# Selective scan on one core: input products from TensorE for two states at a time, C rows spread by DMA, scan loops unrolled

### What does this kernel compute?

```
# u, delta: (L=2048, D=384); A: (D, N); Bm, Cm: (L, N); N = 16, 16, 64
deltaA = exp(delta[..., None] * A)
dBu    = delta[..., None] * Bm[:, None, :] * u[..., None]
h[t]   = deltaA[t] * h[t-1] + dBu[t]              # for each channel and state
y      = einsum('ldn,ln->ld', h, Cm) + u * D
```

### What was edited?

- delta*u is turned (tokens on partitions) once for each chunk and group, by TensorE transposes and ScalarE copies. B is computed a second time with tokens on partitions.
- The product B*delta*u of a pair of states comes from TensorE: ScalarE multiplies the identity with a column of B (128x128, eight times for each pair and chunk), which writes a diagonal matrix with the two states' columns interleaved; a matmul of the turned delta*u with 256 such columns gives 128 tokens of both states in PSUM. VectorE's multiplication is gone.
- The scan takes its decay from SBUF (bf16 stack's room, four slots) and its input from PSUM, at every second element. The unit of work is now one group of one pair of states in one chunk: two scans, one GpSimd multiplication of 128x1024, four matmuls of 256 columns for the input and two of 512 for the sum. There are 576 units, 192 pairs.
- Rows of C are stored to DRAM and come back spread over 128 partitions by one DMA for each pair and chunk, four slots deep.
- VectorE's split of the B and C rows into three bf16 parts, and the DMAs that stacked them, are gone.
- All engines' scan loops are written out. Input matmuls use two pairs of PSUM banks; a unit's sum is issued five units behind its input.

Declarations, semaphores and buffers that only moved are left out of the diff.

```diff
+PAIR = 2
+BLOCK_Q = tuple(NC * n // PAIR for n in BLOCK_N)
+Q0 = (0, BLOCK_Q[0], BLOCK_Q[0] + BLOCK_Q[1], sum(BLOCK_Q))
+SB = CK // P
+A_RING, H_RING, C_RING, D_RING = 4, 6, 4, 3
+A_AHEAD, D_AHEAD, SUM_LAG = 3, 2, 5
+BU_BANKS = (3, 5)
+TURN_BANK = 7
...
+        b_diag = [dtu[:, s, 0:2 * CK].rearrange("p (b t n) -> p b t n", b=SB, n=PAIR) for s in range(D_RING)]
...
-        h_slot = scratch[:, 3 * L // 2:].rearrange("p (s j t) -> p s j t", s=H_SLOTS, j=NJ)
+        h_slot = scratch[:, 0:NJ * L].rearrange("p (s n t) -> p s n t", s=H_RING, n=PAIR)
+        dtu_turned = scratch[:, NJ * L:NJ * L + 2 * SB * DI].rearrange("p (s b d) -> p s b d", s=2, b=SB)
+        a_slot = stack_all[:].rearrange("p a t -> p (a t)").bitcast(F32).rearrange("p (s n t) -> p s n t", s=A_RING, n=PAIR)
+        c_slot = [c_row[:, 0:2, :], c_row[:, 2:4, :], row_stage[:, 0:2, :], row_stage[:, 2:4, :]]
...
-                sp.wait_ge(s_split, NC * (k + 1))
-                for g in range(max(1, 2 * BLOCK_N[k] // 32)):
...
+                n = BLOCK_N[k]
+                for c in range(NC):
+                    sp.wait_ge(s_staged, NC * k + c + 1)
+                    sp.dma_start(c_dram[k][:, ck(c)], row_stage[n:2 * n, c, :]).then_inc(s_c_stored, 16)
+                sp.wait_ge(s_c_stored, 16 * NC * (k + 1))
+                sp.wait_ge(s_dt_x, NJ * NC * (k + 1))
+                for q in range(BLOCK_Q[k]):
+                    c, pair = q // (n // PAIR), q % (n // PAIR)
+                    if q >= C_RING:
+                        sp.wait_ge(s_hc, NJ * (Q0[k] + q - C_RING + 1))
+                    slot = (Q0[k] + q) % C_RING
+                    sp.dma_start(c_slot[slot], c_dram[k][PAIR * pair:PAIR * pair + PAIR, ck(c)].unsqueeze(0).broadcast_to([P, PAIR, CK])
+                                 ).then_inc(s_c_load[slot], 16)
...
+        def unit(k, v):
+            q = v // NJ
+            return Q0[k] * NJ + v, Q0[k] + q, q // (BLOCK_N[k] // PAIR), q % (BLOCK_N[k] // PAIR), v % NJ
+        UNITS = [NJ * q for q in BLOCK_Q]
...
-                for c in range(NC):
-                    base = STEP0[k] + c * n
...
+                for v in range(UNITS[k]):
+                    at, pair_at, c, pair, j = unit(k, v)
+                    if j == 0:
+                        pool.wait_ge(s_carry, pair_at + 1)
+                        pool.wait_ge(s_c_load[pair_at % C_RING], 16 * (pair_at // C_RING + 1))
+                    h = h_slot[:, at % H_RING]
+                    pool.tensor_tensor(h, h, c_slot[pair_at % C_RING], ALU.mult).then_inc(s_hc, 1)
...
-                for c in range(NC):
-                    base = STEP0[k] + c * n
...
+                def decay(v):
+                    at, _, c, pair, j = unit(k, v)
+                    if at >= A_RING:
+                        act.wait_ge(s_scan, PAIR * (at - A_RING + 1))
+                    for i in range(PAIR):
+                        state_n = PAIR * pair + i
+                        act.activation(a_slot[:, at % A_RING, i, :], delta[:, j, ck(c)], ACT.Exp,
+                                       scale=a_sb[k][:, j, state_n:state_n + 1]).then_inc(s_a, 1)
+                def carry(q):
+                    at, pair_at, _, pair, _ = unit(k, NJ * q)
+                    act.wait_ge(s_scan, PAIR * (at + NJ))
+                    half = at % H_RING
+                    act.activation(state[:, :, PAIR * pair:PAIR * pair + PAIR], h_slot[:, half:half + NJ, :, CK - 1],
+                                   ACT.Copy).then_inc(s_carry, 1)
+                def spread_b(q, lo, hi):
+                    at, pair_at, c, pair, _ = unit(k, NJ * q)
+                    if lo == 0:
+                        if pair_at >= D_RING:
+                            act.wait_ge(s_bu, NJ * (pair_at - D_RING + 1))
+                        act.wait_ge(s_bt, NC * k + c + 1)
+                    for item in range(lo, hi):
+                        b, i = item // PAIR, item % PAIR
+                        state_n = PAIR * pair + i
+                        ins = act.activation(b_diag[pair_at % D_RING][:, b, :, i], ident[:], ACT.Copy,
+                                             scale=b_turned[:, SB * c + b, state_n:state_n + 1])
+                    if hi == SB * PAIR:
+                        ins.then_inc(s_b_diag, 1)
+                def take_turned(c, j):
+                    item = NJ * (NC * k + c) + j
+                    act.wait_ge(s_turn, item + 1)
+                    source = bn((5 + j, j)[c] if c < 2 else TURN_BANK).rearrange("p (b d) -> p b d", b=SB)
+                    act.activation(dtu_turned[:, c % 2, :, j * P:(j + 1) * P], source, ACT.Copy).then_inc(s_dtu_turned, 1)
+                for c in range(2):
+                    for j in range(NJ):
+                        take_turned(c, j)
+                for q in range(D_AHEAD):
+                    spread_b(q, 0, SB * PAIR)
+                for v in range(A_AHEAD):
+                    decay(v)
+                cut = (0, 3, 6, SB * PAIR)
+                for v in range(UNITS[k]):
+                    _, _, c, pair, j = unit(k, v)
+                    q = v // NJ
+                    if q and j == 0:
+                        carry(q - 1)
+                    if v + A_AHEAD < UNITS[k]:
+                        decay(v + A_AHEAD)
+                    if q + D_AHEAD < BLOCK_Q[k]:
+                        spread_b(q + D_AHEAD, cut[j], cut[j + 1])
+                    if pair == 1 and 1 <= c < NC - 1:
+                        take_turned(c + 1, j)
+                carry(BLOCK_Q[k] - 1)
...
-                def split(c):
+                def stage_rows(c):
                     dve.wait_ge(s_bc_rows, NC * k + c + 1)
-                    rows = bn(4 + c % 2, G)
-                    link(dve.tensor_copy(parts[0:G, 0, ck(c)], rows))
...
+                    dve.tensor_copy(row_stage[0:G, c, :], bn(4 + c % 2, G)).then_inc(s_staged, 1)
+                    dve.wait_ge(s_bt_in, NC * k + c + 1)
+                    dve.tensor_copy(b_turned[:, SB * c:SB * c + SB, 0:n],
+                                    bank[:, 3, 0:SB * n].rearrange("p (b n) -> p b n", b=SB)).then_inc(s_bt, 1)
...
-                def b_times(s, v, c, fresh=False):
-                    if v == 0:
...
+                for v in range(UNITS[k]):
+                    at, _, c, pair, j = unit(k, v)
+                    b0 = BU_BANKS[at % 2]
+                    bu = bank[:, b0:b0 + 2, :].rearrange("p b (t n) -> p n (b t)", n=PAIR)
+                    dve.wait_ge(s_bu, at + 1)
+                    if at >= H_RING:
+                        dve.wait_ge(s_ysum, at - H_RING + 1)
+                    for i in range(PAIR):
+                        state_n = PAIR * pair + i
+                        dve.wait_ge(s_a, PAIR * at + i + 1)
+                        dve.tensor_tensor_scan(h_slot[:, at % H_RING, i, :], a_slot[:, at % A_RING, i, :], bu[:, i, :],
+                                               state[:, j, state_n:state_n + 1], ALU.mult, ALU.add).then_inc(s_scan, 1)
+                    if c and (pair, j) == (1, 1):
+                        take_y(c - 1)
...
+                    for b in range(SB):
+                        for j in range(NJ):
+                            ins = pe.matmul(bank[:, 3, b * n:(b + 1) * n], u[:, j, c * CK + b * P:c * CK + (b + 1) * P], w_x_sb[k][:, j, 0:n],
+                                            start=j == 0, stop=j == NJ - 1)
+                    ins.then_inc(s_bt_in, 1)
...
-                    def skip():
-                        for j in range(NJ):
...
+                def turn_dtu(c, j):
+                    item = NJ * (NC * k + c) + j
+                    if j == 0:
+                        pe.wait_ge(s_dtu, NC * k + c + 1)
+                    if c >= 2:
+                        pe.wait_ge(s_dtu_turned, item)
+                    for b in range(SB):
+                        ins = pe.transpose(bank[:, (5 + j, j)[c] if c < 2 else TURN_BANK, b * P:(b + 1) * P],
+                                           dtu[:, j, c * CK + b * P:c * CK + (b + 1) * P], ident[:])
+                    ins.then_inc(s_turn, 1)
+                def drive(v):
+                    at, pair_at, c, pair, j = unit(k, v)
+                    if at >= 2:
+                        pe.wait_ge(s_scan, PAIR * (at - 1))
+                    if pair == 0:
+                        pe.wait_ge(s_dtu_turned, NJ * (NC * k + max(c, 1)) + (NJ if c < 2 else j + 1))
+                    pe.wait_ge(s_b_diag, pair_at + 1)
+                    for b in range(SB):
+                        ins = pe.matmul(bank[:, BU_BANKS[at % 2] + b // 2, b % 2 * (P * PAIR):(b % 2 + 1) * (P * PAIR)],
+                                        dtu_turned[:, c % 2, b, j * P:(j + 1) * P],
+                                        b_diag[pair_at % D_RING][:, b].rearrange("p t n -> p (t n)"), start=True, stop=True)
+                    ins.then_inc(s_bu, 1)
+                def add_up(v):
+                    at, _, c, pair, j = unit(k, v)
```

(149 more changed lines are left out.)

36 lines of the change are left out of this document (5 added, 31 removed).

### What did one profiled run look like?

The page is one execution under the profiler, slowest core; times in us unless marked ns, Lnnn a source line. Parts: engine busy times, 40 slices in busy tenths (PEclk is TensorE's granted clock), DMA queues, the critical chain, the costliest instruction groups (busy, mean ns, idle before and its releaser), DMA issues.

```text
span 3461.8 us, 30438 instructions
## 1 busy us (share of the span) xinstructions
PE 2725.0 (79%) x7674; PEld 1007.3 (29%) x7674; DVE 2904.0 (84%) x2874; ACT 1679.7 (49%) x2700; POOL 1461.5 (42%) x457
## 2 busy tenths in 40 slices
PE   5777788677788677777777777777855998999998
PEld 2222232222332222222222222232332322222233
DVE  5799976999957999999999999999673887888721
ACT  2654535555526555555555555555212365666640
POOL 2366650566622666666666666666323000000000
PEclk8788898788898788888888888888866799999999
DMA  2000000000000000000000000000103101000000
GB/s 43 12 0 0 0 0 5 7 0 0 0 0 18 0 0 0 0 0 0 0 0 0 0 0 0 0 0 0 34 0 105 60 9 28 5 10 6 0 1 18
DMA packets 21467, 31.70 MB, mean 9 GB/s; under 512 B 8077, under 2 KB 15248, under 8 KB 21393
## 3 DMA queue, kind: packets, MB, share of 16 engines
q1 hardware_dynamic: 18928, 22.93, 2.4%
q0 software_dynamic: 2464, 7.87, 1.0%
HBM read 17.27 MB, written 11.01 MB: 8 GB/s over the span
## 4 chain that ended last, share of the span: by engine, by line
issue 59%; PE 27%; DVE 6%; ACT 2%; DMA 2%; POOL 1%; SPq 1%; POOLq 1%; ACTq 0%; DVEq 0%
PE bank L1204 5%; PE bank L1233 4%; PE bank L1217 4%; PE bank L1323 2%; PE bank L1105 2%; PE bank L1274 1%; PE bank L1003 1%; DVE region L747 1%; PE bank L1034 1%; POOL scratch L431 1%; DVE region L728 1%; DMA stack<-c_row 1%; PE bank L960 1%; PE bank L1179 1%; PE bank L970 1%
## 5 line engine op out<-in xcount | busy, mean ns | idle before, releaser
L431 POOL TENSOR_TENSOR scratch<-scratch,c_row 128x1536 f32<-128x1536 f32 x384 | 1320.8, 3440 | 694.9 <-ACT state L562 694.6
L793 DVE TENSOR_TENSOR_SCAN scratch<-bank,state,scratch 128x512 f32<-128x512 f32 x1152 | 1390.9, 1260 | 2.0 <-ACT bank L582 2.0
L1073 PE MATMUL bank<-scratch,ident 128*128 128x512 f32 x2304 | 1310.5, 715 | 48.3 <-DVE region L773 40.8
L582 ACT ACTIVATE bank<-region,a 128x512 f32<-128x512 f32 x1152 | 794.9, 690 | 323.0 <-DVE scratch L793 322.3
L1073 PEld LDWEIGHTS bank<-scratch,ident 128*128 128x128 f32 x2304 | 521.6, 227 | 618.4 <-issue 524.9
L785 DVE TENSOR_TENSOR scratch<-region,bank 128x1536 f32<-128x1536 f32 x384 | 662.4, 1725 | 4.2 <-PE bank L1086 4.2
L882 DVE TENSOR_REDUCE max_part<-bank 128x1 f32<-128x512 f32 x768 | 478.6, 683 | 131.2 <-PE bank L1204 130.6
L1086 PE MATMUL bank<-stack,weights 96*128 96x512 bf16 x384 | 153.9, 401 | 491.0 <-DVE scratch L785 486.0
L637 ACT ACTIVATE scratch<-bank 128x1024 f32<-128x1024 f32 x384 | 373.2, 1021 | 232.5 <-PE bank L1233 232.2
L562 ACT ACTIVATE state<-scratch 128x3 f32 (+1 forms) x384 | 79.5, 207 | 649.2 <-DVE scratch L793 649.2
L1086 PEld LDWEIGHTS bank<-stack,weights 96*128 (+1 forms) x384 | 37.2, 97 | 823.9 <-issue 607.6
(11 more groups left out here) (194 smaller groups left out, 1809.7 us busy)
## 6 DMA issues: line engine op xcount, KB each, us to landing
qk_parts<-scratch SPq DMA_DIRECT2D x12, 384.0 KB
qk_parts<-region SPq DMA_DIRECT2D x12, 384.0 KB
stack<-qk_parts POOLq DMA_DIRECT2D x8, 384.0 KB, 3.7
stack<-scratch SPq DMA_DIRECT2D x18, 128.0 KB, 2.4
region<-qk_parts SPq DMA_DIRECT2D x1, 1536.0 KB, 9.4
stack<-qk_parts SPq DMA_DIRECT2D x4, 384.0 KB, 12.1
scratch<-qk_parts POOLq DMA_DIRECT2D x1, 1536.0 KB, 9.6
region<-qk_parts POOLq DMA_DIRECT2D x1, 1536.0 KB, 10.5
```

Source lines behind the costliest of these rows:

```text
L431: pool.tensor_tensor(h_slot[:, i], h_slot[:, i], cr, ALU.mult).then_inc(s_hc, 1)
L582: act.activation(bn(A_BANK + j), delta[:, j, ck(c)], ACT.Exp, scale=a_sb[k][:, j, bass.ds(s + i, 1)]).then_inc(s_a[j], 1)
L793: dve.tensor_tensor_scan(h_slot[:, i, j, :], bn(A_BANK + j), h_slot[:, i, j, :], state[:, bass.ds(s + i, 1), j:j + 1].rearrange("p a b -> ...
L1073: ins = pe.matmul(bn(j), ident[:], h_slot[:, v % H_SLOTS, j, :], start=first, stop=last, skip_group_check=True)
```

### What were the times without the change?

| what | before |
|---|---|
| median of 3 runs | 3461.15 us (3461.05 to 3464.04) |
| span of the profiled execution | 3461.8 us |
| VectorE (DVE) busy | 2904.0 us, 84% |
| TensorE matmul (PE) busy, weight load (PEld) | 2725.0 us, 79%; 1007.3 us, 29% |
| ScalarE (ACT) busy | 1679.7 us, 49% |
| GpSimd (POOL) busy | 1461.5 us, 42% |
| mean granted TensorE clock | 0.859 |
| packets of the DMA queues | 31.70 MB |

### Did it help?

New time over old: 1.0435, so slower.

The kernel became slower: 3612.9 us (median of 4 runs, 3606.24 to 3615.78) against 3461.1 us, a ratio of 1.0435 with a 95% interval of 1.0418 to 1.0452. The forecast was 2980 us.

A forecast was written before the change was run, and what follows sets the result against it. With four engines at 73 to 100% of a pair, the order of hand-overs was to decide, at 7.7 us a pair. 3461 - 515 (scan) + 35 (lead, tail, dropped split) gave about 2980 us, 8 times in 10 between 2880 and 3120.

The forecast's parts named there:

- expected gain of about 515 us: In the scan, 192 pairs of states at 7.7 us each take 1480 us instead of about 1993, saving 515 us.
- ring of hand-overs: Between pairs, carry, product, sum, input and scan form a loop of 6.8 us, 8.1 at the lower clock; taken as 7.7.
- TensorE's price, 5.3 us a pair: In the scan, TensorE has 12 units of 512 columns a pair, at 0.44 us each when dense: 5.3 us.
- 0.77 us: In the loop between pairs, the time of a 512-column matmul at the lower clock, making the loop some 8.1 us.
- ScalarE's and GpSimd's shares: Per pair in the scan: ScalarE 6.7 us, with eight diagonals at 0.3 each; GpSimd 6.88 us, as before.
- the wrong fear: In the scan, TensorE stays at its lower clock: 10.6 us a pair, some 3535 us in all; chance of slower 0.05.
- 35 us forecast for lead, tail and dropped split: Outside the steady scan: about 12 us a block ahead of it, tail 5, dropped split gives some back; 35 us net.

### Why was the prediction wrong?

**The main cause.** The change moved the product of B and delta*u from VectorE to TensorE, in f32, and TensorE became the bound at the very pace that VectorE had set before. A pair of states takes 10.35 us of TensorE without a gap, where it took 10.38 us of VectorE. The expected gain of about 515 us did not come at all, and a longer lead ahead of each scan (87 us) and slower scan stretches (69 us, most of it at chunk boundaries) made the kernel 152 us slower. With the input products made from bf16 operands, and nothing else changed, the kernel took 3095 us instead of 3613; with half of the f32 sum left out it took 3165 us. Columns on TensorE, from either group of its matmuls, give the time back, until the ring of hand-overs described below sets the pair (7.65 and 8.1 us in these two runs).

**The step that failed: TensorE's price, 5.3 us a pair.** The prediction counted 12 matmuls of 512 columns for a pair (six for the input, six for the sum). It took a row of 12 matmul records in 5.32 us for 12 matmuls and charged 0.44 us for each. In f32 each matmul is two records, so 512 columns cost 0.86 us and a pair 24 records of 0.43, that is 10.3 us. The page before had said so: its sum over states is 384 steps of three matmuls, 1152, and stands there with x2304. The same trace has two bf16 matmuls of 512 columns, one record each:

```profile
L1073 PE MATMUL bank<-scratch,ident 128*128 128x512 f32 x2304 | 1310.5, 715 | 48.3 <-DVE region L773 40.8
...
1450.64 0.39 PE L1086 MATMUL bank<-stack,weights 96*128 96x512 bf16 x1 [2.01 <-DVE scratch L785]
...
1450.86 0.38 PE L1090 MATMUL bank<-stack,weights 96*128 96x512 bf16 x1
```

The Trainium skill, on the page FP8 and Floating Point Precision, TensorE Precision Notes, gives true FP32 as four passes through the array. The trace agrees: 512 columns in f32 take two records of 0.43 us, about four times the 0.22 us between the starts of these two bf16 matmuls. At the measured 10.35 us a pair, TensorE's 1987 us for 192 pairs equal the 1993 us that the steps took before; with this price the forecast would have been no gain in the scan, and the lead on top.

**The order of hand-overs: the right ring, and a number by luck.** The prediction let a ring set the pair: ScalarE's carry after a pair's last scan, GpSimd's product, TensorE's sum, the input issued behind it, the next scan. It added these up to 6.8 us at the full clock and 8.1 us at the lower one and took 7.7 us. The ring is real: with the input products in bf16 its hand-overs add up to the whole pair of 7.65 us, and with half of the sum left out to 8.1 us. But the near match of 7.7 and 7.65 is luck. The run had the full clock (1.00), its sum took 1.82 us for a forecast of 0.9, and its input, in bf16, 0.64 us with the hand-over for a forecast of 0.9. The 0.77 us that the prediction charged for 512 columns at the lower clock came from four records at a mixed clock (granted 0.61 in that stretch); a record at the lower clock took 0.88 us, and an f32 matmul is two.

**ScalarE's and GpSimd's shares: right.** Sixteen of ScalarE's diagonals of B took 4.79 us, 0.30 each as estimated, GpSimd's product 2.36 us for an estimate of 2.3, and VectorE waited for neither engine in the steady scan (its waits there are all for TensorE's input). VectorE's scan from every second element of PSUM takes 1256 ns, as before (1255).

**The clock: the wrong fear.** The way to a slower time that the prediction named was TensorE at its lower clock, 10.6 us a pair and 3535 us. That the pair came out near this size, at 10.35 us, is luck: in the scans the clock was granted at 0.98 to 0.99 (0.84 to 0.86 before). The doubling sat in the second record of every f32 matmul.

**The lead: 35 us forecast for lead, tail and dropped split; the leads alone grew by 87.** The second computation of B, with tokens on partitions, was left without a price: 24 records for each chunk take 5.3 us at the lower clock (0.50), 64 us over twelve chunks, on the path to delta, the scan's step size. With a third of them the leads were 34 to 41 us shorter (the leads of traces that differ in nothing ahead of the scan spread over 7 us), and the kernel took 3563 us. The turning copies and diagonals, which the prediction did price, account for most of what is left: in the first block the time from VectorE's first step of the softplus that makes delta to the first scan grew from 33 to 41 us. That part was read from the traces and not tested.

**The boundary between chunks: not seen.** VectorE reads a finished chunk's sum only after the fifth unit of the next chunk, and TensorE needs the banks just then. It waited 3.8 us, did the next 5.3 us of work at half its clock, and VectorE stood still for 9.2 us. With the sum read one unit earlier those matmuls had the full clock and the scan stretches were 53 us shorter; the kernel then took 3559 us. The other 16 us of the longer scan stretches stay open.

### What carries over to other kernels?

Before work moves to TensorE in f32, compare the records in the profile with the matmuls in the program: here an f32 matmul was two records (an f32 transpose one), and the price of a column is that of both. An engine that is relieved gives nothing if the work lands on one that then needs as much per turn; sum the new owner's turn first, from start to start. Where a ring of buffers has a reader that comes once in a while (here the end of a chunk), place that reader a turn ahead of the engine that waits for it, above all if that engine works at a lower clock after it stood still, as TensorE did here (granted 0.50 after a wait of 3.76 us).

### What did the runs show of the hardware?

- A matmul with few columns did not get cheaper at the lower clock: 24 f32 records with weights of 128x128 took 5.30 us with 16 columns and 5.38 us with 64, 0.22 us each (granted clock 0.50); the weight loads beside them took 0.33 us each (median).
- Weight loads of 0.19 us in f32, one for each record of 256 columns, stayed hidden at the full clock: the records started 0.22 us apart, half of the 0.43 us of 512 columns.
- TensorE's f32 transposes of 128x128 were one record each (144 for 144), four of them in 0.44 us, where an f32 matmul was two records.
- VectorE's small multiplication of the identity by a column (128x128, SBUF to SBUF) took 277 ns in the kernel before and 1973 ns on average after (up to 3471), where it came to run while GpSimd was at work on SBUF; in the first block the three ended at 115.7 us, just behind GpSimd's at 115.4. The Trainium skill, on the page SBUF — State Buffer, Who interferes with whom, says that such an operation can contend for a port pair with GpSimd, and that the later one blocks. The trace fits; no run here took it apart.
